# Two recurrences, a quantized FFN and a mixture of experts: x split and turned ahead, recurrence two among the w_down products, routing in chunks of eight tiles

### What is the reference?

```python
# layer 0: an LSTM, then a gated FFN on quantized values
a = x_t @ Wx + b + h @ Wh                       # 4 gates of 256, in a scan over t
i, f, o, g = sigmoid(a_i), sigmoid(a_f), sigmoid(a_o), tanh(a_g)
c = f * c + i * g;  h = o * tanh(c)
up   = act_qdq(qx @ lpbq_dequant(w_up).T)       # act_qdq: 16 bits, scale from the maximum of the whole tensor
gate = act_qdq(qx @ lpbq_dequant(w_gate).T)     # qx = act_qdq(all h)
gate = act_qdq(gate * fixed_qdq_u16(sigmoid(gate)))
x = x + act_qdq(gate * up) @ lpbq_dequant(w_down).T
# layer 1: a plain recurrence, then a mixture of experts over its 4096 states
h = tanh(h @ Wh + x_t @ Wx + b)                 # in a scan over t
probs = softmax(flat @ router_w + router_b);  the two largest of 8 are the weights
shared = gelu(flat @ sw1 + sb1) @ sw2 + sb2     # 256 -> 512 -> 256
expert = gelu(flat @ rw1[e] + rb1[e]) @ rw2[e] + rb2[e]
x = x + shared + sum of the two chosen experts by weight
```

### What was edited?

Recurrence one: ScalarE and VectorE split x into its float16 parts up to three pairs of steps ahead, a DMA turns both parts, and one x product covers two steps (128 columns instead of 64). The bias is computed once, kept in SBUF, and written to PSUM by ScalarE before the products instead of by two bias products a step. The gates lie in three banks, f, then i and g, then o, and f's tanh and product go ahead. Four pieces of w_down are quantized in the last two turns. The x2 sums are turned by DMA instead of by PE, and recurrence two starts at the sixth pair of w_down products, three steps to a pair (33 steps); its tanh writes the float16 high part itself. The remaining 31 steps go two to a stage into the shared expert, which now has 32 stages of one hidden tile and three to drain, with its down products three stages behind. The router takes eight tiles at a time at stages 0, 4, 9 and 16, finds its two choices by two maxima instead of by pairwise comparison, and gets its exponentials from tanh. The experts' transposed rows and hidden values have room of their own.

```diff
+RNN_FROM = 5
+RNN_SLOTS = 3
+EARLY = (PAIRS - RNN_FROM) * RNN_SLOTS
+LAG = 3
+STAGES = 4 * SUPERS
+BATCH_AT = (0, 4, 9, 16)
...
 BIAS_SLOTS1 = D // P
-GATE_ORDER = [0, 1, 2, 3, 6, 7, 4, 5]
-EARLY_FILLS = 2
+GATE_ORDER = [2, 3, 0, 1, 6, 7, 4, 5]
+XRING = 4
+AHEAD = XRING - 1
+STEPS = 2 * XRING
+PARTS = ((0, 0), (0, 1), (1, 0), (1, 1), (2, 0), (2, 1), (3, 0), (8, 0), (8, 1), (3, 1), (4, 0), (4, 1),
+         (5, 0), (5, 1), (6, 0), (6, 1), (7, 0), (7, 1))
+EARLY_PARTS = 11
+FILL_AT = (13, 15, 19, 21, 23, 25, 27)
 X_CHUNKS = (0, 2, 6, 12, 20, TILES)
...
+            def turn_x(j):
+                sp.wait_ge(x_low, j + 1)
+                if j >= XRING:
+                    sp.wait_ge(x_used, j - XRING + 1)
+                sp.dma_start_transpose(xt[:, j % XRING, :, :, :].rearrange("p h k c -> p (h k) c"),
+                                       xs[:, j % XRING, :, :].rearrange("p h d -> p (h d)")
+                                       ).then_inc(x_turned[j % XRING], 16)
+
+            load_x(1)
...
+                for dst, src in ((xh_t, x2h[n % 4]), (xl_t, x2l[n % 4])):
+                    sp.dma_start_transpose(dst[:, 2 * n:2 * n + 2, :, :].rearrange("p j k c -> p (j k) c"),
+                                           src).then_inc(d_x2[n % 4], 16)
+                if n >= RNN_FROM - 1 and n < PAIRS - 1:
+                    load_part(n - RNN_FROM + 1)
+            for i in range(EARLY_PARTS, len(PARTS)):
+                load_part(i)
+                if i - EARLY_PARTS < 4:
...
+            def gate_ps(par, s):
+
+                bank, at = (0, s) if s < 2 else (2, s - 2) if s < 6 else (4, s - 6)
+                return ps[:, bank + par, at * P:(at + 1) * P]
+
+            def biases(par):
+
+                for bank, s0, s1 in ((0, 0, 2), (2, 2, 6), (4, 6, 8)):
+                    mm = pe.matmul(ps[:, bank + par, 0:(s1 - s0) * P], brow0, sel0[:, s0 * P:s1 * P], start=True, stop=False,
+                                   skip_group_check=True)
+                mm.then_inc(bias_ps, 1)
+
+            def x_part(slot, par, half):
+
+                for s in range(4 * half, 4 * half + 4):
+                    g = GATE_ORDER[s]
                     for k in range(KD):
                         cols = slice(k * GATES + g * P, k * GATES + (g + 1) * P)
-                        hi = xt[:, slot, 0, k * P + u * N:k * P + (u + 1) * N]
-                        lo = xt[:, slot, 1, k * P + u * N:k * P + (u + 1) * N]
-                        for w, v in ((wx_h, hi), (wx_l, hi), (wx_h, lo)):
-                            pe.matmul(o, w[:, cols], v, start=False, stop=False, skip_group_check=True)
-
-            def h_part(t, u):
-
+                        for w, h in ((wx_h, 0), (wx_l, 0), (wx_h, 1)):
+                            mm = pe.matmul(gate_ps(par, s), w[:, cols], xt[:, slot, h, k, :], start=False, stop=False,
+                                           skip_group_check=True)
+                if half:
+                    mm.then_inc(x_used, 1)
+
+            def h_part(t, u, par):
+
+                def products(pairs, low):
+                    for s, k in pairs:
+                        g = GATE_ORDER[s]
+                        cols = slice(k * GATES + g * P, k * GATES + (g + 1) * P)
+                        for w in ((wh_h,) if low else (wh_h, wh_l)):
+                            mm = pe.matmul(gate_ps(par, s)[:, u * N:(u + 1) * N], w[:, cols], hb[:, u, low, k * N:(k + 1) * N],
+                                           start=False, stop=low == 1, skip_group_check=True)
+                    return mm
+
+                f, ig, o = ([(s, k) for s in slots for k in range(KD)] for slots in (range(2), range(2, 6), range(6, 8)))
                 pe.wait_ge(h_hi, t + 1)
...
-                    for low in (0, 1):
-                        if low and slots[0] == 0:
-                            pe.wait_ge(h_lo, t + 1)
-                        for s in slots:
-                            g = GATE_ORDER[s]
-                            o = gate_ps(u, s)
-                            for k in range(KD):
-                                cols = slice(k * GATES + g * P, k * GATES + (g + 1) * P)
-                                v = hb[:, u, low, k * N:(k + 1) * N]
-                                for w in ((wh_h,) if low else (wh_h, wh_l)):
-                                    mm = pe.matmul(o, w[:, cols], v, start=False, stop=low == 1, skip_group_check=True)
...
+            def lstm_turn(i, pieces, last):
+
+                for r in range(STEPS):
+                    q, u = r // 2, r % 2
+                    h_part(STEPS * i + r, u, q % 2)
+                    if not (last and q == XRING - 1):
+                        n = (q + 1) % XRING
+                        if u == 0:
+                            pe.wait_ge(x_turned[n], 16 * i + 16 * (1 + (q + 1) // XRING))
+                        pe.wait_ge(o_preset if u else fig_preset, XRING * i + q + 1)
+                        x_part(n, n % 2, u)
+                    for n, w in enumerate(pieces):
+                        if r != PIECE_AT[len(pieces)][n][3]:
+                            continue
...
+            def rnn_x(t):
+
+                if t % 4 == 0:
+                    pe.wait_ge(d_x2[t // 4 % 4], 32 * (t // 16 + 1))
+                if t >= 2:
+                    pe.wait_ge(r_full, t - 1)
+                pe.matmul(ps[:, 4 + t % 2, 0:SC], brow1[:, :], sel1[:, :], start=True, stop=False, skip_group_check=True)
+                for o in range(KD):
                     for k in range(KD):
-                        for h in range(2):
-                            at = part_ * 512 + k * 2 * P + h * P
-                            mm = pe.transpose(ps[:, 4 + j % 2, :].bitcast(F16)[:, at:at + P],
-                                              v[:, h * D + k * P:h * D + (k + 1) * P], ident16[:, :])
...
+            def rnn_h(t):
+
+                def state(low, k):
+                    if t == 0:
+                        return r0[:, low, k * N:(k + 1) * N]
+                    return (xl_t if low else xh_t)[:, (t - 1) // 2, k, (t - 1) % 2 * N:((t - 1) % 2 + 1) * N]
+
+                if t:
+                    pe.wait_ge(r_hi, t)
+                for low in (0, 1):
+                    if low and t:
+                        pe.wait_ge(r_lo, t)
+                    for o in range(KD):
+                        for k in range(KD):
+                            cols = slice(k * D + o * P, k * D + (o + 1) * P)
+                            for w in ((rh_h,) if low else (rh_h, rh_l)):
+                                mm = pe.matmul(ps[:, 4 + t % 2, o * N:(o + 1) * N], w[:, cols], state(low, k),
+                                               start=False, stop=low == 1, skip_group_check=True)
+                mm.then_inc(r_sum, 1)
+
+            def rnn_step(t):
+                rnn_h(t)
+                if t + 1 < T:
+                    rnn_x(t + 1)
...
+            for n in range(4, PAIRS):
+                pe.wait_ge(x2_new, n - 3)
+                if n == RNN_FROM:
+                    rnn_x(0)
+                for it in range(IT):
+                    if n % 4 == 0:
+                        pe.wait_ge(o_lo, IT * (n // 4) + it + 1)
+                    mm = down_products(n // 4, n % 4, it)
+                    if it == IT - 1:
+                        mm.then_inc(down, 1)
+                    if n >= RNN_FROM and it % 2:
+                        rnn_step((n - RNN_FROM) * RNN_SLOTS + it // 2)
+
+            def hidden_up(m):
+
+                c, ht = m // 4, m % 4
+                use = up_use(m)
+                if ht == 0:
+                    pe.wait_ge(r_lo, SUPER_T * (c + 1))
+                if use >= 3:
+                    pe.wait_ge(bank_free, use - 2)
+                n = 0
+                for k in range(KD):
+                    for low, v in ((0, xh_t), (1, xh_t), (0, xl_t)):
+                        at = E * EXP + low * 1024 + k * H1 + ht * P
+                        mm = pe.matmul(ps[:, use % 3, :], big16[:, at:at + P], v[:, 4 * c:4 * c + 4, k, :],
+                                       start=n == 0, stop=n == 5)
+                        n += 1
+                mm.then_inc(up1, 1)
+
...
+                for tt in range(4):
+                    for hp, wp in ((0, 0), (0, 1), (1, 0)):
+                        at = E * EXP + 2048 + wp * 1024 + ht * D
+                        pe.matmul(ps[:, 3 + tt // 2 * 3, (tt % 2) * D:(tt % 2 + 1) * D],
+                                  h1(hp, ht)[:, tt * P:(tt + 1) * P], big16[:, at:at + D],
+                                  start=ht == 0 and hp == 0 and wp == 0 and tt % 2 == 0, stop=False,
+                                  skip_group_check=True)
+                if ht == 3:
+                    pe.wait_ge(bank_free, weight_use(c // 2) + 1)
+                    for b in range(2):
+                        for tt in (2 * b, 2 * b + 1):
```

(258 more changed lines are left out.)

848 lines of the change are left out of this document (327 added, 521 removed).

### Where does the old version spend its time?

The page is one execution under the profiler, slowest core; times in us unless marked ns, Lnnn a source line. Parts: engine busy times, 40 slices in busy tenths (PEclk is TensorE's granted clock), DMA queues, the critical chain, the costliest instruction groups (busy, mean ns, idle before and its releaser), DMA issues.

```text
span 1011.2 us, 33810 instructions
## 1 busy us (share of the span) xinstructions
PE 893.1 (88%) x12502; PEld 672.5 (67%) x12503; DVE 647.9 (64%) x1506; ACT 472.4 (47%) x805; POOL 239.0 (24%) x211
## 2 busy tenths in 40 slices
PE   4899999997998777799789889999994999999992
PEld 3899999996444333244578756666663888888881
DVE  5477776556643999799765466666674555565551
ACT  3233333334543999588555555555551333333330
POOL 1000000000000000000000014444436666656554
PEclk9899999998999899999799989999996999999996
DMA  9500000000000000000001323343434777777763
GB/s 232 143 0 0 0 0 2 1 0 2 0 0 1 1 0 0 0 1 0 1 2 42 101 62 109 117 109 130 131 98 111 139 105 107 101 100 103 98 85 42
DMA packets 87219, 57.51 MB, mean 57 GB/s; under 512 B 56049, under 2 KB 81028, under 8 KB 87174
## 3 DMA queue, kind: packets, MB, share of 16 engines
q1 hardware_dynamic: 71278, 33.61, 15.3%
q0 software_dynamic: 15856, 23.27, 12.4%
q10 hardware_dynamic: 40, 0.01, 0.0%
HBM read 19.19 MB, written 28.27 MB: 47 GB/s over the span
## 4 chain that ended last, share of the span: by engine, by line
PE 73%; DVE 8%; issue 7%; ACT 6%; DMA 2%; POOL 1%; DVEq 1%; SPq 0%; POOLq 0%; ACTq 0%
PE ps L600 11%; PE ps L839 10%; PE ps L523 10%; PE ps L856 9%; PE ps L539 9%; PE ps L626 5%; PE ps L684 4%; PE ps L778 4%; PE ps L742 3%; DVE maxes L1317 2%; PE ps L513 2%; DVE big L1337 2%; ACT big L968 1%; ACT tmp L965 1%; PE ps L676 1%
## 5 line engine op out<-in xcount | busy, mean ns | idle before, releaser
L474 POOL DMA_INDIRECT out<-tmp,wt_l x78 | 126.0, 1615 | 82.3 <-issue 52.6
L1106 ACT ACTIVATE tmp<-ps,b_t 128x256 f32<-128x256 f32 x156 | 65.5, 471 | 158.8 <-PE ps L839 158.8
L600 PE MATMUL ps<-xh,wt_h 128*128 (+1 forms) x288 | 112.0, 389 | 30.4 <-DVE maxes L1317 22.4
L839 PE MATMUL ps<-xl,big 128*128 128x256 f16 x936 | 111.2, 276 | 9.4 <-DMA xl<-rows 8.2
L600 PE MATMUL ps<-xh,wt_l 128*128 (+1 forms) x288 | 111.6, 387 | 0.0
L600 PE MATMUL ps<-xl,wt_h 128*128 (+1 forms) x288 | 111.2, 386 | 0.0
L1317 DVE TENSOR_REDUCE maxes<-big x72 | 87.7, 1220 | 35.5 <-ACT big L957 28.7
L856 PE MATMUL ps<-big,xl 128*128 x936 | 108.4, 273 | 0.0
L839 PEld LDWEIGHTS ps<-xl,big 128*128 x936 | 91.9, 99 | 23.9 <-issue 12.2
L523 PEld LDWEIGHTS ps<-big 128*128 128x128 f16 x3072 | 95.3, 99 | 17.8 <-issue 17.8
L523 PE MATMUL ps<-big 128*128 128x64 f16 x3072 | 103.2, 195 | 3.7 <-issue 3.7
(11 more groups left out here) (240 smaller groups left out, 1730.6 us busy)
## 6 DMA issues: line engine op xcount, KB each, us to landing
tmp<-in_L_ffn_rw SPq DMA_DIRECT2D x16, 512.0 KB, 4.4
out<-xn SPq DMA_DIRECT2D x16, 256.0 KB, 5.3
rows<-wt_l POOLq DMA_DIRECT2D x1, 1862.0 KB, 9.2
xn<-in_x SPq DMA_DIRECT2D x2, 768.0 KB, 16.8
out<-tmp,wt_l POOLq DMA_INDIRECT x78, 3.9
big<-in_L_cond_Wx SPq DMA_DIRECT2D x1, 1024.0 KB, 5.7
big<-in_L_cond_Wh SPq DMA_DIRECT2D x1, 1024.0 KB, 8.0
xn<-in_x SPq DMA_DIRECT2D x2, 512.0 KB, 13.2
```

The costliest lines, as they stand in the source:

```text
L474: pool.indirect_dma_start(out[:, :], bass.IndirectOffsetOnAxis(dst_i[:, at:at + 1], 0), yr[u][:, h * D:(h + 1) * D], None, bounds_check=T ...
L600: mm = pe.matmul(o, w[:, piece, k * P:(k + 1) * P], r[x][:, k, :, :], start=n == 0, stop=n == 5)
L839: mm = pe.matmul(ps[:, 2 * (u % 2) + ht // 2, (ht % 2) * UROWS:(ht % 2 + 1) * UROWS], big16[:, ds(e * EXP + low * 1024 + k * H1 + ht * P, P)],
L1106: ins = act.activation(hfr[u % 2][:, ht * UROWS:(ht + 1) * UROWS], ps[:, 2 * (u % 2) + b, (ht % 2) * UROWS:(ht % 2 + 1) * UROWS], ACT.Gelu ...
```

### How fast was the old version?

| | before |
|---|---|
| time, median of 3 | 1014.47 us |
| profiled execution: its own time / its span | 1012.93 us / 1011.2 us |
| granted TensorE clock, mean | 0.958 |
| busy: PE / DVE / ACT / POOL | 893.1 (88%) / 647.9 (64%) / 472.4 (47%) / 239.0 us (24%) |
| chain that ended last | PE 73%, DVE 8%, issue 7%, ACT 6%, DMA 2% |
| L523 and L539, products with x and with h of recurrence one | 3072 each, 103.2 and 102.8 us busy |
| L626, w_down products | 384 of 281 ns and 192 of 280 ns each, 122.4 us busy |
| L640, turns of x2 by PE | 128 of 225 ns each, 10.2 us busy |
| L436, rows stored by indirect DMA | 64, 75.2 us busy on POOL |

### Faster or slower?

The edit cost 1.3% of the run time.

The changed kernel takes 1027.2 us (median of 4 runs, 1024.77 to 1028.81) against 1013.76 us for the kernel before (4 runs): ratio 1.0132, 95% interval 1.0107 to 1.0158. It is slower by 13 us, where 960 us had been forecast. The whole interval lies above 1, so the loss is real, but at 1.3% it is under the 2% from which a change is called slower here.

What follows compares the result with a forecast made beforehand. Recurrence one was taken as bound by PE's and the state chain's nearly equal loops, the middle by PE's work, with the expert stage unchanged. 1014.5 - 26 (recurrence one) - 29 (middle) = 959.5, say 960 us; 80% range 944 to 982.

Steps and rivals of the forecast that it cites:

- the term for stalls in the middle of the kernel: From the first w_down product to the first expert: 10 us of new stalls allowed beside about 250 us of PE work.
- The middle's sum without the loop: First w_down product to first expert: 289 us before; about 250 us of PE work and 10 us of stalls, minus 29.
- The term for PE's work: First w_down product to first expert: about 250 us, with 63 for w_down, 64 x 1.6 for steps, 8 x 10.8 for shared expert and routing.
- The expert stage: The experts' part after the middle: stays as it was, about 226 us.
- A step of 3.0 us bound by the chain of state: Recurrence one: PE needs 2.9 us a step, the state chain 3.0 and ends last; 225 us becomes about 199, minus 26.
- 7 for the start: Recurrence one: a slower start, included in the about 199 us beside 64 steps of 3.0 us.
- The strongest way to the other side: 64 transposing DMAs on one in-order queue come late, ScalarE's presets and copies delay gate tanh: 1 us more per step, 1024 us.
- An x product of 128 columns: Recurrence one: estimated at 55 ns, from 33 ns for 64 columns and 109 ns for 256; 24 a step.

### Why was the prediction wrong?

**The main cause.** The step that failed is the term for stalls in the middle of the kernel, from the first w_down product to the first product of an expert. The prediction took this part as bound by PE: 250 us of work and 10 us of new stalls. By its own prices 116 us of the work (63 for w_down and 33 steps of recurrence two at 1.6) lay in the stretch in which recurrence two runs among the w_down products. In the changed kernel the middle took 315.4 us, and PE was idle for 49 of them, not 10; that stretch alone took 158.5 us.

What stood there was a loop through SyncE's DMA queue, whose order the prediction never followed. On that queue the load of each expert weight part stood behind the two transposes of the pair's x2 (the sums of the w_down products, the input of recurrence two). ScalarE's and VectorE's work on the part stood ahead of the next pair's x2, and that x2 was what the next transposes waited for. The loop closed once for each pair of w_down tiles: transposes issued 2.5 us (in three turns 3.1 to 3.8), load about 4.1, high and low part 2.3, x2 summed and split 2.6 with the step's tanhs and low part between, in all 11.80 us on average, eleven times.

With the load put ahead of the transposes, and nothing else changed, the stretch took 115.1 us (PE busy 102.4 of them), the middle 271.1, and the kernel 986.65 instead of 1027.2 us. With recurrence two's 12 x products a step (about 13 us of PE work) left out of this stretch instead, the stretch still took 156.2 us and the kernel 1023.46 (one run). So the loop is what turned a gain of 26 us over the kernel before into a loss of 13; PE's work, the recurrence's own chain and the transposes as such are not. The loop needs two orders, that of SyncE's queue and that of ScalarE and VectorE, which take the part ahead of the next x2; only the first was changed in a run.

The Trainium skill, page "DMA: Bandwidth & Descriptors", section "Anatomy of one DMA — SWDGE (gpsimd) path", states a rule that bears on this: a DMA's semaphore wait is served on the issuing sequencer, before dispatch. The traces agree, for a queue of another kind, SyncE's: in one turn of the loop the load's only wait of its own (for its buffer to be read out) had ended at 603.9 us, and it was issued at 609.06, 5.2 us later, behind the two transposes.

**The middle's sum without the loop: right in kind, 7 us short.** It was forecast that the first eight steps of recurrence two, alone before, would be filled with w_down products, that the last routing and the table would be hidden, and that x2's turns on DMA would free PE: a gain of 29 us. The prediction had 289 us for the middle before, where the trace has 293.2, so its 29 us would lead to 264. With the load ahead it was 271.1 us, a gain of 22 (275.3 and 18 in the trace of the kernel that also has the second move below). The term for PE's work was good: 250 us, against 248.3 busy with the load ahead and 266.0, at a lower clock, in the changed kernel. The stalls were the part that was too small even so: 23 us of idle PE instead of 10. PE no longer waited 8.2 us for the first expert's rows, already in the changed kernel. No run took these parts of the change out one by one, so what each is worth is not shown. The expert stage was 229.5 us before and 228.2 to 230.0 after; that it would stay was forecast, at 226.

**Recurrence one: the mechanism right, the size not.** A step of 3.0 us bound by the chain of state, and 26 us of gain, were forecast; the whole up to w_down gained 6.8. The step is 3.12 us, and the chain does bind it (PE waits 0.17 us for h): 63 intervals at 0.12 us more are 7.6 us. Five times PE stood at the turn of a quantized weight piece that VectorE had not made yet, 1.67 us each, 8.3 us. With that turn alone put one step later the kernel took 1018.33 instead of 1027.2 us, and with both this move and the load's 978.48 us. This turn was in the kernel and had no term in the sum. And from 41 to 54 us two intervals took 6.29 and 7.10 us, 7.2 more than two steps: PE stood 3.64 us within a step for no cause that the profile names, and VectorE waited 4.3 us for the load of w_up, which SyncE issues at 41.50 us behind a turn of x, where before it stood behind plain loads only and was issued at 20.34. That this order is the cause of the 4.3 us was not tried. With 1.7 us of a later start and 1.8 us in the last two turns these are 26.6 us, of which the forecast had held 7 for the start; what remains is about the miss of 19. The kernel before had slow intervals of its own at its start (8.60, 4.66 and 4.79 us).

**The presets and the x turned by DMA: right for recurrence one.** The strongest way to the other side was put there: 64 transposes on one queue that waits in order, too late for the products, and ScalarE too busy, priced at 1 us for each step of recurrence one, 1024 us in all. That the time came out near that number is luck: the reason is another. In the steady step ScalarE's preset of 0.58 us ends before f's tanh, and the x products show no wait but 0.6 us in all for a transpose. An x product of 128 columns was estimated at 55 ns: 24 pass in 1.50 us with the tail of the last, some 56 ns each. Half of the 64 transposes named are those of x2, one stage later, and no price was put on them; there a queue that waits in order did cost 40 us, though not by late transposes but by what stood behind them.

### What carries over to other kernels?

When several streams share a DMA queue, write down for each transfer which engine's result it waits for and which engine waits for it, and follow that around once: if the path returns to the queue, its length is a period. Compare it with PE's work for the same turn before any sum is made. A transfer whose own wait ends early goes ahead of one whose wait ends late; here one such statement was worth 41 us. The same holds for PE's own order: a product whose input is made beside the current step belongs behind the next step.

### What did the runs show that was not expected?

The stretch paced by a loop outside PE had a lower clock too: for about the same matmuls PE was busy 93.0 us at a granted clock of 0.82 with the loop, and 75.1 us at 0.96 without it. So a busy share of 72% (93.0 of 129.7 us) had hidden that PE needed only 75 us.
